# Three logit banks instead of two in attention b, with turns, keys, queries and values in the two other banks

**Profiler page.** How to read it: one execution, slowest core, us unless ns; L and a number is a source line. 1 busy time by engine, 2 the same in 40 slices (tenths; PEclk the granted TensorE clock), 3 DMA queues, 4 the chain that set the end, 5 groups by cost and what they waited for, 6 DMA issues and landing times.

```text
span 1046.1 us, 18768 instructions
## 1 busy us (share of the span) xinstructions
PE 799.8 (76%) x5474; PEld 627.5 (60%) x5474; DVE 616.1 (59%) x2803; ACT 425.6 (41%) x908; POOL 410.6 (39%) x420
## 2 busy tenths in 40 slices
PE   3676633999997698988898887988987199999700
PEld 2455422999996465655665565655664189999600
DVE  3678740333433878687878788687773224243375
ACT  1333201344442355555555554545555044444311
POOL 6546673675653101013040402213112338556544
PEclk9878855999998699999899999999999589999955
DMA  2557914678776434334051533334140257777451
GB/s 63 186 169 245 305 52 148 204 231 252 230 236 187 129 122 124 102 115 151 31 195 61 165 102 109 117 111 135 60 148 22 96 182 231 234 250 231 131 155 40
DMA packets 113829, 158.54 MB, mean 152 GB/s; under 512 B 12672, under 2 KB 84352, under 8 KB 113728
## 3 DMA queue, kind: packets, MB, share of 16 engines
q1 hardware_dynamic: 93408, 92.27, 28.0%
q10 hardware_dynamic: 11232, 46.17, 14.4%
q0 software_dynamic: 9088, 18.89, 5.0%
HBM read 84.83 MB, written 72.45 MB: 150 GB/s over the span
## 4 chain that ended last, share of the span: by engine, by line
PE 57%; DVE 21%; issue 12%; POOL 5%; SPq 1%; DMA 1%; ACT 1%; ACTq 0%; DVEq 0%; POOLq 0%
PE bank L1387 13%; PE bank L1396 13%; DVE masked L1148 7%; PE bank L1468 7%; PE bank L1441 6%; PE bank L1453 4%; PE bank L1298 3%; PE bank L1306 2%; PE bank L1378 2%; POOL xg L371 2%; DVE l_st L844 2%; DVE H L860 2%; PE bank L1339 2%; PE bank L1457 1%; PE bank L1425 1%
## 5 line engine op out<-in xcount | busy, mean ns | idle before, releaser
L686 ACT ACTIVATE arena<-bank 128x512 f32<-128x512 f32 (+1 forms) x392 | 203.9, 528 | 189.3 <-PE bank L1457 151.5
L1148 DVE CUSTOM_DVE_ANT_0 masked<-bank,mask 128x512 bf16<-128x512 f32 (+3 forms) x512 | 223.8, 488 | 89.1 <-PE bank L1441 89.1
L1441 PE MATMUL bank<-k_alone,q_stack 128*128 128x512 f32 (+3 forms) x512 | 180.1, 395 | 53.2 <-DVE hmax L1148 40.9
L686 ACT ACTIVATE scratch<-bank,arena 128x256 f32<-128x256 f32 x312 | 123.4, 474 | 160.9 <-PE bank L1387 160.8
L371 POOL DMA_INDIRECT xg<-H,slot x128 | 124.3, 971 | 91.3 <-DVE slot L955 54.5
L1453 PE MATMUL bank<-q_stack,k_alone 128*128 128x512 f32 (+3 forms) x512 | 152.9, 341 | 2.3 <-ACT arena L686 2.3
L1396 PEld LDWEIGHTS bank<-arena,scratch 128*128 128x128 f32 x1248 | 151.3, 192 | 3.9
L1387 PE MATMUL bank<-arena 128*128 128x256 f32 x624 | 152.9, 390 | 0.0
L1396 PE MATMUL bank<-arena,scratch 128*128 128x128 f32 x1248 | 151.6, 275 | 0.0
L1441 PEld LDWEIGHTS bank<-k_alone,q_stack 128*128 128x128 f32 x512 | 94.1, 205 | 77.0 <-DVE hmax L1148 65.1
L380 POOL DMA_INDIRECT yg<-arena,dest x104 | 100.3, 964 | 85.9 <-DVE dest L1026 64.2
(11 more groups left out here) (193 smaller groups left out, 1030.5 us busy)
## 6 DMA issues: line engine op xcount, KB each, us to landing
arena<-in_experts ACTq DMA_DIRECT2D x78, 578.0 KB
xg<-pad_rows SPq DMA_DIRECT2D x34, 1056.0 KB, 13.2
arena<-xg SPq DMA_DIRECT2D x78, 132.0 KB
q_stack<-q_rows SPq DMA_DIRECT2D x32, 256.0 KB, 2.7
k_alone<-k_rows SPq DMA_DIRECT2D x128, 64.0 KB, 2.5
yl<-yg SPq DMA_DIRECT2D x24, 256.0 KB, 5.2
k_rows<-parts SPq DMA_DIRECT2D x24, 256.0 KB, 2.5
q_rows<-parts SPq DMA_DIRECT2D x24, 256.0 KB, 2.5
```

The costliest lines, as they stand in the source:

```text
L686: return nc.scalar.activation(out_, in_, fn, **kw).then_inc(S[name], 1)
L1148: nc.vector.tensor_tensor_reduce(out=masked[:, done[0] % 2, 0:m], in0=src[:, c:c + m], in1=mask[:, L - m:L], scale=1.0, scalar=NEG, op0=AL ...
L1441: ins = nc.tensor.matmul(bank[(3 * h + u) % 2][:, c0:c0 + (qt + 1) * P], q_stack[:, n % RK, qt * P:(qt + 1) * P], k_alone[:, n % RK, h % 4 ...
```

**Old kernel.**

| | before |
|---|---|
| median of 3 runs | 1041.42 us |
| lowest, highest | 1040.46, 1046.18 us |
| the profiled execution | 1047.89 us, its span 1046.1 us |
| PE busy | 799.8 us (76%) |
| PEld busy | 627.5 us (60%) |
| DVE busy | 616.1 us (59%) |
| ACT busy | 425.6 us (41%) |
| POOL busy | 410.6 us (39%) |
| chain of waits by engine | PE 57%, DVE 21%, issue 12% |

**Reference program.**

```python
x = x + attn_b(layernorm(x))
q, k, v = (split_heads(x @ W.T) for W in (Wq, Wk, Wv))
logits = jnp.einsum('bhqd,bhkd->bhqk', q, k) * scale
logits = jnp.where(causal_mask, neg, logits)
logits = logits - jnp.max(logits, axis=-1, keepdims=True)
attn = exp(logits) / sum(exp(logits))
out = jnp.einsum('bhqk,bhkd->bhqd', attn, v) @ Wo.T
```

**Patch.** The three query-major units of a head get banks 0, 1 and 7, one each. The turned rows and the keys of the next batch move from bank 7 to bank 5, the queries stay in bank 5 but come one head later, and the values go to bank 4, two heads later. VectorE's sum of the output projection into X comes ahead of the maxima of its step, not behind them.

```diff
--- before.py
+++ after.py
@@ -207,7 +207,9 @@
         dest = [sb(f"dest{k}", [P, C], U32) for k in range(NY)]
 
         bank = [ctx.enter_context(nc.psum_tensor(f"bank{k}", [P, L], F32)) for k in range(8)]
-        BACK, TURN, PV, MISC = bank[4:]
+        BACK, TURN, PV = bank[4:7]
+
+        ASK = [bank[0], bank[1], bank[7]]
 
 
         xgs = [nc.dram_tensor(f"xg{k}", (ROWS, RW), F32, kind="Internal").ap() for k in range(LAYERS)]
@@ -815,13 +817,13 @@
                     exps(s - LAG)
                 if 0 <= b + 1 < B:
                     if r == 9:
-                        misc_copy(hT2[:, :], MISC, "t2_turned", "t2_copied", b + 1, ("v_mm", b, 1))
+                        misc_copy(hT2[:, :], TURN, "t2_turned", "t2_copied", b + 1, ("v_mm", b, 1))
                     if r == 10:
-                        misc_copy(k_hi, MISC, "k_mm", "k_hi", b + 1, ("kq_stored", b, 16 * 6))
-                    if r == 11:
+                        misc_copy(k_hi, TURN, "k_mm", "k_hi", b + 1, ("kq_stored", b, 16 * 6))
+                    if r == 12:
                         misc_copy(q_hi, TURN, "q_mm", "q_hi", b + 1, ("kq_stored", b, 16 * 6))
-                    if r == 12:
-                        v_copy(b + 1, MISC)
+                    if r == 14:
+                        v_copy(b + 1, BACK)
                 n = (s - LAG - 4) // 4
                 if (s - LAG) % 4 == 0 and 0 <= n < B * NG:
                     pv_copy(n)
@@ -1140,7 +1142,7 @@
                 done = [0]
                 for u in range(3):
                     ve.wait_ge(S["logit_mm"], at("logit_mm", h, u + 1))
-                    src = bank[(3 * h + u) % 2]
+                    src = ASK[u]
                     for qt, c in Q_UNIT[u].items():
                         m = (qt + 1) * P
                         if at("max_done", h, done[0]) > 1:
@@ -1236,6 +1238,8 @@
                 n = (s - 5) // 4
                 if s % 4 == 1 and 0 <= n < B * NG:
                     max_into_q(n)
+                if r == 12 and 0 <= b - 1 < B:
+                    x3_sum(b - 1)
                 if 0 <= s < NHEADS:
                     maxima(s)
                     if s % 4 == 3:
@@ -1254,15 +1258,13 @@
                         wait(ve, "t2_turned", b, 1)
                         norm("l2", nrm2, X[:, b + 1, :, :], b + 1)
                     if r == 11:
-                        low_part(k_lo, MISC, k_hi, "k", b + 1)
+                        low_part(k_lo, TURN, k_hi, "k", b + 1)
                     if r == 12:
                         low_part(q_lo, TURN, q_hi, "q", b + 1)
                 n = (s - LAG - 7) // 4
                 if (s - LAG - 7) % 4 == 0 and 0 <= n < B * NG:
                     normalize(n)
                 if 0 <= b - 1 < B:
-                    if r == 12:
-                        x3_sum(b - 1)
                     if r == 13:
                         norm("l3", H[:, b - 1, :, 0:D], X[:, b - 1, :, :], b - 1)
                 if 0 <= b - 2 < B:
@@ -1435,10 +1437,9 @@
                 n = h // 4
                 if u == 0 and h % 4 == 0:
                     pe.wait_ge(S[f"kq_loaded{n % RK}"], at(f"kq_loaded{n % RK}", n // RK, 16 * 5))
-                before_h, before_u = divmod(3 * h + u - 2, 3)
-                wait(pe, "max_done", before_h, Q_MAX[before_u])
+                wait(pe, "max_done", h - 1, Q_MAX[u])
                 for qt, c0 in Q_UNIT[u].items():
-                    ins = nc.tensor.matmul(bank[(3 * h + u) % 2][:, c0:c0 + (qt + 1) * P],
+                    ins = nc.tensor.matmul(ASK[u][:, c0:c0 + (qt + 1) * P],
                                            q_stack[:, n % RK, qt * P:(qt + 1) * P],
                                            k_alone[:, n % RK, h % 4, 0:(qt + 1) * P], start=True, stop=True)
                 ins.then_inc(S["logit_mm"], 1)
@@ -1527,13 +1528,13 @@
                 if 0 <= b + 1 < B:
                     if r == 9:
                         pe.wait_ge(S["l2_normed"], at("l2_normed", b + 1, T))
-                        turn(nrm2, 7, "t2_turned", b + 1, ("t2_copied", b + 1, 1))
+                        turn(nrm2, 5, "t2_turned", b + 1, ("t2_copied", b + 1, 1))
                     if r == 10:
-                        project(wk, b + 1, 7, "k_mm", ("k_lo", b + 1, 1))
-                    if r == 11:
+                        project(wk, b + 1, 5, "k_mm", ("k_lo", b + 1, 1))
+                    if r == 12:
                         project(wq, b + 1, 5, "q_mm", ("q_lo", b + 1, 1))
-                    if r == 12:
-                        project_v(b + 1, 7)
+                    if r == 14:
+                        project_v(b + 1, 4)
                 n = (s - LAG - 6) // 4
                 if (s - LAG - 6) % 4 == 0 and 0 <= n < B * NG:
                     values_back(n)
```

**Outcome.** New time over old: 0.9857, so faster.

| | before | after |
|---|---|---|
| median | 1043.65 us (4 runs) | 1030.70 us (4 runs) |
| lowest, highest | 1040.46, 1046.18 us | 1024.94, 1032.34 us |
| ratio after / before | | 0.9857, 95% interval 0.981 to 0.9905 |
| span of the profiled execution | 1046.1 us | 1030.6 us |
| attention b, start of the first head's maxima to start of the last head's (VectorE) | 452.3 us | 439.1 us |

The change brought 1.4%, 13 us by the medians. Attention b is 13.2 us shorter, which is nearly the whole difference of 15.5 us between the two spans.

The account below looks back on a forecast made before the run. In attention b, TensorE and VectorE were taken to alternate as the engine waited for. Gains of 25 + 10 + 2 less 6 made 31 us, so 1041 becomes 1011 us, 8 times in 10 between 994 and 1030.

Parts of the forecast that it names:

- The price of the moves: Attention b: turned rows, keys and queries sharing TURN with turned maxima cost 6 us, against 2 us from the earlier sum.
- waits for one bank: Normed rows' turn, keys and queries share TURN with turned maxima: about 0.8 us in each of 7 batches, 6 us.
- the early sum: Batch b's sum ahead of the twelfth head's maxima frees BACK earlier, a gain of 2 us.
- The worth of the lead: Attention b: TensorE one unit further ahead saves 32 x 0.77 = 25 us at value matmuls, 10 us at 24 other waits.
- A chain through queries, high part, low part and turned maxima: One bank's chain drains TensorE and VectorE once a batch: 6 us each, 42 us, ending at 1052 us; slower had 0.07.
- the later load of keys and queries: Keys and queries are stored one head later; the three heads left should hide it; no cost in the sum.
- The clock: Attention b: clock at 90% or more may fall when TensorE idles less, taking part of the gain; no size given.

**Why the prediction was wrong.**

- **The size.** 1011 us was forecast, in a range of 994 to 1030, and 1030.7 was measured. The direction was right, and the gain was 13 us where 31 were forecast.
- **The price of the moves: this is the step that failed.** To free a third bank for logits, the turned rows, keys and values of the next batch went to other banks, the queries and values came one and two heads later, and the sum of the output projection moved ahead of the maxima. The forecast put this at 6 us of waits for one bank, less 2 us gained by the early sum, which no row stood behind. With the third bank and all moves kept, but every unit of logits waiting, as before, for the maxima of the second unit back, the kernel took 1061.0 us against 1041.65 before, ratio 1.0186. So the moves cost 19 us where 4 were forecast, some 15 of the 18 us that are missing, and that is the main cause of the small gain. The forecast did not ask what each move puts next to what. The values' projection went directly ahead of a value burst, which the forecast did not price at all: alone, in the kernel before, it costs 10.5 us. The early output sum, booked as a gain, alone costs 10.5 us, since it puts 2.2 us of VectorE work ahead of the maxima that TensorE is waiting for. The later queries alone cost 5.7 us, since VectorE needs their high part in the step in which they are made.
- **The worth of the lead, forecast at 35 us: near in size, by luck, and wrong in place.** The lead is the one more unit of logits that TensorE may make ahead of VectorE. The kernel with the moves but without the lead took 1061.0 us and the changed one 1030.7, so the lead is worth 30 us (34 by the ratios). It was placed at every value burst, 32 times 0.77 us. The trace shows the third unit ready at only one burst in four. Nearly half of its worth, 1.7 us of 3.5 us a batch, lies in heads 11 and 12, where it hides the price of two of the moves. Ahead of the bursts of heads 6 and 14, TensorE has waited in heads 5 and 13 for bank 5 (TURN), where the turn of the maxima must wait until VectorE has read the ranks or made the queries' low part; TensorE's wait there rose from 8.1 to 14.4 us for the ranks and from none to 11.5 us for the queries. With the ranks, the router's logits, the turned rows and the queries sent through bank 6, which is idle between two value bursts, the kernel took 1015.7 us, and there the lead was worth 44 us (1059.5 without it). The shared bank thus costs 15 us with the lead, where 6 had been forecast, and 1.5 us without it. The Trainium skill (PSUM — Partial Sum Buffer, "PSUM bank collisions raise a hardware error") tells authors to guard PSUM by bank and quadrant of partitions, or more simply by bank, and not by address. This kernel guards by bank, and no run here shows what happens without. For these waits it makes no difference: the turn writes all 512 columns of the bank, the ranks' own among them.
- **A chain through queries, high part, low part and turned maxima was named as the strongest way to the other side, at 6 us a batch or 42 us.** It is there: VectorE waits 10.3 us, in 7 waits, for the high part when the lead is taken away, and 0.3 us in the changed kernel. The third bank hides it. Alone it is the smallest of three prices.
- **That the later load of keys and queries is hidden** held. The logits wait for a load only in the first head of the first batch, for about 5 us before and 6 us after; no later batch waits.
- **The clock.** The forecast let it fall because TensorE idles less. The stage's time at half clock (1.2 GHz, against 2.4) did grow, from 13.7 to 34.1 us, in five stretches of 6.8 us. But the trace shows each beginning in a wait, as told below. In the kernel before, heads 4 and 5 take 7.8 us in two batches at full clock and 8.9 us in the one with 6.8 us at half; with three banks and the output sum in its old place they take 7.8 and 8.9 us; in the changed kernel 8.9 us in all five. An estimate from these: the clock cost 5 us after and 2.5 us before (0.7, 1.0 and 0.8 us in three batches), and some 2.5 us of the missing gain are its share.
- **What stays open.** The 19 us are the moves' price without the lead, and the prices do not simply add. With the lead, the sum back in its old place changed nothing (1030.6 us), and heads 11 and 12 take 8.6 us, as before the change. What the values' place costs there was not measured. Nor was the move of the turned rows and keys alone. Taking back the values or the queries alone, without the lead, gave 1058.1 and 1061.0 us, nothing that can be told from 1061.0. By the ratios the three single prices have intervals of some 4 us either way.

**What to carry to other kernels.**

A deeper buffer between two engines is worth its depth only where the producer can fill it before the next burst. So look in the step before each burst for another resource at which the producer stops: here the other users of the bank that the turn needs. Making room for the buffer has a price of its own. Undo the buffer alone and keep the moves, and the two come apart (here 30 us gained and 19 us paid), though part of what a buffer gains can be that it hides what it cost to make room. Price each move by what it now stands directly ahead of, not by whether its bank is free.

**What the runs showed of the hardware.**

The clock fell after a long wait, and the wait was long because TensorE had got ahead. Busy time and granted clock of TensorE after, in stretches around head 5 of two batches (columns: stretch, its length and PE busy, clock, DMA share, GB/s):

```profile
500.00:506.00 6.00, 5.96 (x59) 1.00 0.16 48
506.00:509.00 3.00, 0.83 (x6) 1.00 0.00 0
509.00:516.00 7.00, 6.32 (x24) 0.51 0.16 53
516.00:520.00 4.00, 4.00 (x45) 1.00 0.93 300
558.00:564.00 6.00, 5.98 (x59) 1.00 0.16 45
564.00:567.00 3.00, 0.88 (x7) 1.00 0.00 0
567.00:574.00 7.00, 6.26 (x24) 0.51 0.16 47
```

TensorE was busy almost without a gap, then stood still in one piece of 2.9 us for the ranks, and the clock was at half when it came back. Before the change the same wait was 1.6 us, since TensorE arrived later, and two of the five batches kept full clock. TensorE was busier on the whole (802.7 us of a shorter span against 799.8) and had less clock (0.886 on average against 0.897). The Trainium skill (TensorE: Matmul & The Clock Gate, "What's actually happening") has it that the low clock is the default state and that activity releases it. By that page the wait is what brings the clock down, and the rows above agree. With the ranks and the queries out of TURN the stage had 23.9 us at half clock instead of 34.1. There TensorE stood still for 2.4 us, in each of the five batches, because all three logit banks were full, and each time the clock fell. But not every such wait brings it down: with the output sum in its old place and the three banks, TensorE stood still for 2.8 us in head 5 of batch 3, and the clock stayed full.
